# CIN layer kernel on one core: joined makes and splits, one more split tile, a ring of eight

## Chip, cores, metric

One Trainium2 chip, one of its cores. The metric is the device time in microseconds (us), median of three runs for the kernel before.

## What is computed

A three-layer compressed interaction network on x of shape (512, 39, 16), in float32. Each of the 16 columns d of x is independent until the last sum, so the kernel calls one column a chunk:

```
h = x
for W, b in ((W0, b0), (W1, b1), (W2, b2)):
    z = einsum('bfd,bgd->bfgd', x, h)
    cur = relu(einsum('bfgd,fgl->bld', z, W) + b)      # l = 128
    h, direct = cur[:, :64], cur[:, 64:]               # last layer: direct = cur
out = concat(directs).sum over d
```

## The kernel before

**Tiles and groups.** For one chunk the products z of a layer are cut into tiles of 128 (f, g) pairs by 512 batch columns: 7 tiles in layer 0 (the pairs of x with itself are folded), 20 in layer 1, 20 in layer 2. Two tiles make a group. A tile is either *native*, a float32 matmul of z with the weights wn, or *split*: z is written as hi + lo in the float32r type, and three float32r matmuls (hi with wh, lo with wh, hi with wl) replace the native one. MIX gives the kind of each group: VV (two split tiles, the lo part made by VectorE), PP (two split tiles, lo by GpSimd), PN (one split by GpSimd, one native), V1 (the single last tile of layer 0, hi and lo packed into one operand). TensorE sums all tiles of a layer into one PSUM bank acc.

**Steps.** The work is a fixed list of 24 steps (STEPS), one group each, run once for each iteration i: steps 0 to 9 are layer 1 of chunk i, steps 10 to 13 the last four groups of layer 2 of chunk i-1, steps 14 to 17 layer 0 of chunk i+1, steps 18 to 23 the first six groups of layer 2 of chunk i. Within layers 1 and 2 group 9 comes ahead of group 8 (steps 8 and 12 are group 9). A_LAST is step 9, B_LAST step 13, C_LAST step 17. Iterations 1 to 12 are hardware loops, the others are written out.

**What each engine does, in this order.**

- VectorE, `make` (L384): z = x times h, both tiles of the group at once (128x1024), h in PSUM. For a V group the product goes to the PSUM tile zv, otherwise to a slot of the ring z. `split` (L397, for V1 L394): lo = zv - hi. It stands one step after the make (two steps after for step 17), and waits for ScalarE's rounding of its group.
- ScalarE, `round_products` (L472): hi = z rounded to float32r, into zh; for PN only the one tile. Between the roundings stand, by the constants LAG, `relu_out(1)` (L482 twice and L486: h for layer 2, and the direct part; it waits until TensorE has finished step 9), `relu_last` (L493) and `relu_out(0)` (L482, L486, waits for step 17), and `copy_x3` (L500). `relu_out(1)` stands ahead of the rounding of step 9 + LAG[1] = 16, `relu_out(0)` ahead of that of step 22, `relu_last` ahead of that of step 20.
- GpSimd, `split_products` (L593): lo = z - hi in place in the ring (zl and z share their memory), one instruction for a group (128x512 for PN, 128x1024 for PP). After step 1 and after step 21 it adds a direct part to the sums (L600, L607).
- TensorE, `group` (L694): the matmuls of a step. Its parts are sorted by kind: native ones first (WHOLE), then those that need hi (HIGH), then those that need lo (LOW), with a wait ahead of each kind. The last matmul increments group_used.
- SyncE loads x for the next chunk as soon as the products that read the old one are made.

Every engine runs its own list in order. The ring z has 12 slots: a make waits until TensorE has used the group 12 steps back. zh has room for 8 groups.

```
        if s == (STEP[2, 0] if number and i in (0, D - 1) else A_LAST + LAG[1]):
            relu_out(1, i, ...)
        ...
        round_products(i, s)
```

Of the kernel before, what the change touches and what calls it, by code (L numbers as in the profile page):

```python
# [22 lines left out]
F32 = mybir.dt.float32  # L23
F32R = mybir.dt.float32r
# [12 lines left out]
TILES = {0: 7, 1: 20, 2: 20}  # L37
RING = 12
HIGHS = 8

LAG = {0: 5, 1: 7, 2: 7}
Q = P // 4
# [6 lines left out]
       1: [VV, PN, PP, PN, VV, PN, PP, PN, PN, PS],  # L49
       2: [PP, PN, VV, PN, PP, PN, VV, PN, PN, PS]}  # L50

# [11 lines left out]
STEADY = 1  # L63
WHOLE, HIGH, LOW = range(3)
assert len(STEPS) % RING == 0 == len(STEPS) % HIGHS

# [51 lines left out]
def zh_at(i, s):  # L118

    slot = (groups_over(i if isinstance(i, int) else STEADY, s) - 1) % HIGHS  # L120
    return slot // 2 * 3 + slot % 2 * 2


SPLIT, NATIVE = {}, {}
for _layer in (0, 1, 2):
    for _t in range(TILES[_layer]):
        _v, _p, _n = MIX[_layer][_t // GROUP]
        assert _v + _p + _n == tiles_of(_layer, _t // GROUP)
        assert _v + _p <= 2 - STEP[_layer, _t // GROUP] % 2
        _to = SPLIT if _t % GROUP < _v + _p else NATIVE  # L130
        _to[_layer, _t] = len(_to)
# [65 lines left out]
def cin_kernel(nc, x3_rows, xr_rows, x_rows, w0a, w0b, w1, w1n, w2, w2n, b, ident_dram, out):  # L197
    with ExitStack() as ctx:
# [15 lines left out]
        zl = sb("zl", [P, RING, GROUP, B], F32R)  # L214
        zh = sb("zh", [P, HIGHS // 2 * 3, B], F32R)
        wh = sb("wh", [P, len(SPLIT), L], F32R)
        wl = sb("wl", [P, len(SPLIT), L], F32R)
        wn = sb("wn", [P, len(NATIVE), L], F32)
        direct01 = sb("direct01", [P, B], F32)
        direct2 = sb("direct2", [P, B], F32)  # L220
        sum01 = sb("sum01", [P, B], F32)
        sum2 = sb("sum2", [P, B], F32)
        bias = sb("bias", [P, 3], F32)
# [6 lines left out]


        stage = xb[1][:].rearrange("p t (a l) -> p (t a) l", l=L)
        x_in = [[sem(f"x_in{k}_{g}") for g in range(5)] for k in range(2)]
# [14 lines left out]

        added01, added2 = sem("added01"), sem("added2")
        blank_ready, cleared, less_ready = sem("blank_ready"), sem("cleared"), sem("less_ready")  # L250
# [103 lines left out]
        def _(dve):  # L354
            def make(i, s, par):

                layer, g, off = STEPS[s]
                v, _, _ = mix(i, s)
                rw, n, slot = P, tiles_of(layer, g), slot_of(i, s)
                over = groups_over(i, s)  # L360
                if layer == 0 and isinstance(i, int) and i < 0 and g == 0:
                    dve.wait_ge(xr_first, 16)
                    dve.wait_ge(x3_ready, 1)
                elif layer == 0:
                    dve.wait_ge(xr_in[g // XLOAD], 16 * (i + 2))
                    if g == 0:
                        dve.wait_ge(x3_ready, i + 2)
                else:

                    nth = (i + off) // 2 if isinstance(i, int) else (i + off - (par + off) % 2) // 2  # L370
                    dve.wait_ge(x_in[(par + off) % 2][g // XLOAD], 16 * (nth + 1))
                    if g == 0:
                        dve.wait_ge(h_ready[layer], 2 * (i + 1))
                if v:
                    if not (isinstance(i, int) and vect_over(i, s) == 1):
                        dve.wait_ge(vect_split, vect_over(i, s) - 1)
                    to = zv[0:rw, 0:n, :]
                else:
                    if not (isinstance(i, int) and over <= RING):
                        dve.wait_ge(group_used, over - RING)  # L380
                    to = z[0:rw, slot, 0:n, :]
                t0 = GROUP * g
                xs = xr if layer == 0 else xb[(par + off) % 2]
                dve.tensor_tensor(to, xs[0:rw, t0:t0 + n, :], h[layer][0:rw, :].unsqueeze(1).to_broadcast([rw, n, B]),  # L384
                                  ALU.mult).then_inc(z_made, 1)

# [14 lines left out]
            def iteration(i, par):  # L401

                split_after = {}
                for s in steps_of(i):
                    make(i, s, par)
                    if mix(i, s)[0]:
                        split_after[s + (2 if s == C_LAST else 1)] = s
                    if s in split_after:
                        split(i, split_after.pop(s))
                for s in split_after.values():  # L410
                    split(i, s)


            dve.memset(sum01[:], 0.0).then_inc(cleared, 1)
            dve.memset(sum2[:], 0.0).then_inc(cleared, 1)
            folded, first = stage_at(0, 0), STEP[0, 0]
# [16 lines left out]
            dve.wait_ge(group_used, groups_over(D - 1, A_LAST))  # L433
            dve.wait_ge(added01, D)
            dve.scalar_tensor_tensor(sum01[H:L, :], acc[1][H:L, :], less[H:L, 1:2], sum01[H:L, :],
                                     ALU.max, ALU.add).then_inc(added01, 1)
            dve.wait_ge(group_used, groups_over(D - 1, B_LAST))
            dve.wait_ge(added2, D - 1)
            dve.scalar_tensor_tensor(sum2[:], acc[2][:], less[:, 2:3], sum2[:], ALU.max, ALU.add).then_inc(added2, 1)
            dve.wait_ge(added2, D)  # L440
            dve.wait_ge(group_used, groups_over(D, B_LAST))
# [10 lines left out]
        def _(act):  # L452
# [21 lines left out]
            def relu_out(layer, i, h_free, group, direct):  # L474

                act.wait_ge(group_used, group)
                if layer == 1:
                    act.wait_ge(added01, i + 1)
                if h_free is not None:
# [9 lines left out]
            def relu_last(i):  # L489

                act.wait_ge(group_used, groups_over(i, B_LAST))
                act.wait_ge(added2, i)
                act.activation(direct2[:], acc[2][:], ACT.Relu, bias=bias[:, 2:3]).then_inc(acc_read[2], 1)  # L493
# [61 lines left out]
        def _(pool):  # L555
# [29 lines left out]
            def split_products(i, s):  # L585

                _, p, _ = mix(i, s)
                rw, slot = P, slot_of(i, s)
                if p == 0:
                    return  # L590
                pool.wait_ge(zh_ready, rounded_over(i, s))
                hi = zh[0:rw, zh_at(i, s):zh_at(i, s) + p, :]
                pool.tensor_tensor(zl[0:rw, slot, 0:p, :], z[0:rw, slot, 0:p, :], hi.bitcast(F32),  # L593
                                   ALU.subtract).then_inc(pool_split, 1)

            def add_last(i):

                pool.wait_ge(acc_read[2], i)
                pool.wait_ge(added2, i)
                pool.tensor_tensor(sum2[:], sum2[:], direct2[:], ALU.add).then_inc(added2, 1)  # L600

            def add_first(i):

                pool.wait_ge(acc_read[1], i + 1)
                pool.wait_ge(acc_read[0], i + 2)
                pool.wait_ge(added01, i + 1)
                pool.tensor_tensor(sum01[:], sum01[:], direct01[:], ALU.add).then_inc(added01, 1)  # L607

            def iteration(i):
                number = isinstance(i, int)  # L610
                for s in steps_of(i):
                    split_products(i, s)
                    if s == 1 and not (number and i < 1):
                        add_first(i - 1)
                    if s == B_LAST + LAG[2] + 1 and not (number and (i < 1 or i == D - 1)):
                        add_last(i)

# [3 lines left out]
            pool.wait_ge(bias_in, 16)  # L621
            pool.wait_ge(cleared, 2)
            pool.tensor_scalar(less[:], bias[:], -1.0, None, ALU.mult).then_inc(less_ready, 1)
# [5 lines left out]
            split_weights(2, W2_ORDER, SPLIT_GROUPS[0] + SPLIT_GROUPS[1])  # L629
            with pool.Fori(0, (D - 4) // 2) as pair:  # L630
                iteration(2 * pair + 1)
                iteration(2 * pair + 2)
# [7 lines left out]
        def _(pe):  # L640
            def group(i, s):
# [42 lines left out]
                for m, (kind, w, zz) in enumerate(parts):  # L684
                    if m == 0 or kind != parts[m - 1][0]:
                        if kind == WHOLE:
                            pe.wait_ge(z_made, groups_over(i, s))
                        elif kind == HIGH:
                            pe.wait_ge(zh_ready, rounded_over(i, s))
                        elif v:  # L690
                            pe.wait_ge(vect_split, vect_over(i, s))
                        else:
                            pe.wait_ge(pool_split, pool_over(i, s))
# [28 lines left out]
            pe.wait_ge(ident_in, 16)  # L722
            pe.wait_ge(added01, D + 1)
            for k in range(B // P):
                mm = pe.transpose(acc[1][:, k * L:(k + 1) * L], sum01[:, k * P:(k + 1) * P], ident[:])
            mm.then_inc(turned, 1)
            for n in range(2):
                pe.wait_ge(added2, D + 1 + n)
                for k in range(half_rows):
# [50 lines left out]
```

## Time and profile before

| | |
|---|---|
| median of 3 runs | 562.68 us (562.1 to 562.74) |
| the profiled execution | 562.94 us, of which the span of its instructions is 561.1 us |
| busy: TensorE matmul | 554.2 us, 99% |
| busy: VectorE | 534.9 us, 95% |
| busy: GpSimd | 514.8 us, 92% |
| busy: ScalarE | 389.7 us, 69% |
| DMA queue q1 | 122.24 MB, 57.3% of 16 engines |
| granted TensorE clock | 1.00 over the whole span |

In the trace a matmul row begins when the matmul starts; its end is modelled, so matmuls overlap in the rows and their pitch is the distance between starts. In rows that merge several instructions, "x2" stands behind the first start and the common length. The text behind an idle time in square brackets names what ended it.

### The profile page before, as it was taken

To read this page: it belongs to the slowest core of one execution; us is meant where nothing else is said; L and a number is where in the kernel's file an instruction comes from. 1 tells how busy PE (TensorE), PEld (TensorE's weight loads), DVE (VectorE), ACT (ScalarE), POOL (GpSimd) and SP (SyncE) were. 2 spreads that over 40 slices of the span, in tenths; PEclk is the share of its full clock that TensorE was granted. 3 is DMA by queue.
4 is the path that set the end of the run, shared out by engine and by line. 5 is a ranking of instruction groups with operands and counts; after the bars stand their busy time and mean duration, and the time that the engine had idled before them with its cause. 6 is when DMAs were issued, how large, how long until landed. Compare 5 with 4: busy or idle time off the path is not lost.

```text
span 561.1 us, 7890 instructions
## 1 busy us (share of the span) xinstructions
PE 554.2 (99%) x2013; PEld 377.5 (67%) x2013; DVE 534.9 (95%) x484; ACT 389.7 (69%) x517; POOL 514.8 (92%) x336
## 2 busy tenths in 40 slices
PE   8989999999999999999999999999999999999997
PEld 3445676766767767677677677776676766767665
DVE  4679999999999999999999999999999999999985
ACT  2354686967769686786967769586786967768553
POOL 2287999999999999999999999999999999999995
PEclk9999999999999999999999999999999999999999
DMA  8994992936729185491927639194581927630001
GB/s 334 423 413 178 425 418 98 355 152 238 285 86 371 65 322 201 179 344 47 364 113 267 257 109 375 40 349 175 204 319 72 369 84 285 220 127 23 2 1 37
DMA packets 21103, 122.41 MB, mean 218 GB/s; under 512 B 2400, under 2 KB 3552, under 8 KB 8928
## 3 DMA queue, kind: packets, MB, share of 16 engines
q1 hardware_dynamic: 21088, 122.24, 57.3%
q8 instruction: 6, 0.10, 0.1%
q14 instruction: 9, 0.07, 0.0%
HBM read 121.70 MB, written 0.52 MB: 218 GB/s over the span
## 4 chain that ended last, share of the span: by engine, by line
PE 92%; DMA 5%; DVE 1%; issue 1%; ACT 0%; SPq 0%; DVEq 0%; ACTq 0%
PE acc L694 92%; DMA xr<-in_xr_rows 5%; DVE z L384 1%; ACT zh L472 0%; DVE zv L384 0%; DVE zh L394 0%; DVE sum L444 0%; PE acc L731 0%; SPq L315 0%; SPq L314 0%; SPq L313 0%; PE h_in L731 0%; SPq L273 0%; ACT xr L551 0%; DVEq L380 0%
## 5 line engine op out<-in xcount | busy, mean ns | idle before, releaser
L593 POOL TENSOR_TENSOR zl<-z,zh 128x512 fp32r<-128x512 f32 (+1 forms) x273 | 460.8, 1724 | 17.8 <-ACT zh L472 16.5
L384 DVE TENSOR_TENSOR z<-xb,h_in 128x1024 f32<-128x1024 f32 x259 | 304.8, 1214 | 11.4 <-issue 5.0
L472 ACT ACTIVATE zh<-z 128x512 fp32r<-128x512 f32 (+1 forms) x273 | 214.6, 796 | 105.1 <-DVE z L384 90.8
L694 PE MATMUL acc<-zh,wh 128*128 128x512 f32 x546 | 280.4, 518 | 1.5 <-DVE zh L394 1.5
L694 PE MATMUL acc<-zh,wl 128*128 128x512 f32 x500 | 196.5, 393 | 0.0
L694 PE MATMUL acc<-zl,wh 128*128 128x512 f32 x531 | 179.5, 394 | 0.0
L694 PE MATMUL acc<-z,wn 128*128 128x512 f32 x334 | 170.3, 591 | 0.0
L694 PEld LDWEIGHTS acc<-zh,wh 128*128 128x128 f32 x546 | 102.6, 188 | 58.8 <-issue 25.7
L694 PEld LDWEIGHTS acc<-zh,wl 128*128 128x128 f32 x500 | 94.0, 188 | 55.1 <-issue 40.6
L694 PEld LDWEIGHTS acc<-zl,wh 128*128 128x128 f32 x531 | 99.4, 188 | 24.0 <-POOL zl L593 0.6
L472 ACT ACTIVATE zh<-zv 128x1024 fp32r<-128x1024 f32 (+1 forms) x91 | 87.2, 958 | 35.2 <-DVE zv L384 32.9
L397 DVE TENSOR_TENSOR zl<-zv,zh 128x1024 fp32r<-128x1024 f32 x76 | 93.0, 1223 | 0.4
L384 DVE TENSOR_TENSOR zv<-xb,h_in 128x1024 f32<-128x1024 f32 x61 | 74.7, 1224 | 0.6
L694 PEld LDWEIGHTS acc<-z,wn 128*128 128x128 f32 x334 | 62.7, 188 | 14.2
L384 DVE TENSOR_TENSOR z<-xr,x3p 128x1024 f32<-128x1024 f32 (+1 forms) x34 | 40.6, 1198 | 3.9 <-DMA xr<-in_xr_rows 3.8
L482 ACT ACTIVATE h_in<-acc,bias 64x512 f32<-64x512 f32 x62 | 40.3, 650 | 4.2 <-PE acc L694 3.0
L694 PE MATMUL acc<-z,xb 128*128 128x512 f32 (+2 forms) x78 | 35.1, 600 | 0.6 <-DVE xb L420 0.3
L580 POOL TENSOR_TENSOR wl<-xb,wh 128x128 fp32r<-128x128 f32 (+1 forms) x23 | 12.5, 578 | 21.6 <-ACT wh L460 21.4
L384 DVE TENSOR_TENSOR zv<-xr,x3p 128x1024 f32<-128x1024 f32 (+1 forms) x30 | 28.7, 956 | 0.1
L694 PEld LDWEIGHTS acc<-z,xb 128*128 128x128 f32 (+2 forms) x78 | 14.2, 189 | 20.9 <-issue 19.7
L486 ACT ACTIVATE direct<-acc,bias 64x512 f32<-64x512 f32 x30 | 20.6, 685 | 0.8
L607 POOL TENSOR_TENSOR sum<-sum,direct 128x512 f32<-128x512 f32 x15 | 19.5, 1301 | 0.0
(36 smaller groups left out, 85.1 us busy)
## 6 DMA issues: line engine op xcount, KB each, us to landing
xb<-in_x_rows SPq DMA_DIRECT2D x80, 1024.0 KB, 5.2
xr<-in_xr_rows SPq DMA_DIRECT2D x15, 1024.0 KB, 5.2
xr<-in_xr_rows SPq DMA_DIRECT2D x16, 768.0 KB, 4.4
x<-in_x_rows SPq DMA_DIRECT2D x16, 256.0 KB, 3.6
xb<-in_w SPq DMA_DIRECT2D x2, 768.0 KB, 12.1
xr<-in_xr_rows SPq DMA_DIRECT2D x2, 512.0 KB, 5.2
xb<-in_w SPq DMA_DIRECT2D x2, 512.0 KB, 10.2
xb<-in_w0a SPq DMA_DIRECT2D x1, 448.0 KB, 5.0
```

Of the source, the lines that this page charges most:

```text
L384: dve.tensor_tensor(to, xs[0:rw, t0:t0 + n, :], h[layer][0:rw, :].unsqueeze(1).to_broadcast([rw, n, B]), ALU.mult).then_inc(z_made, 1)
L397: dve.tensor_tensor(zl[0:rw, slot, :, :], zv[0:rw, :, :], zh[0:rw, zh_at(i, s):zh_at(i, s) + 2, :].bitcast(F32), ALU.subtract).then_inc(ve ...
L472: act.activation(zh[0:rw, zh_at(i, s):zh_at(i, s) + k, :], src, ACT.Copy).then_inc(zh_ready, 1)
L482: act.activation(h[layer + 1][half * H:(half + 1) * H, :], acc[layer][0:H, :], ACT.Relu, bias=bias[0:H, layer:layer + 1]).then_inc(h_ready ...
L486: act.activation(direct, acc[layer][H:L, :], ACT.Relu, bias=bias[H:L, layer:layer + 1]).then_inc(acc_read[layer], 1)
L580: pool.tensor_tensor(wl[:, at:at + many, :], stage[:, s0:s0 + many, :], wh[:, at:at + many, :].bitcast(F32), ALU.subtract).then_inc(w_spli ...
L593: pool.tensor_tensor(zl[0:rw, slot, 0:p, :], z[0:rw, slot, 0:p, :], hi.bitcast(F32), ALU.subtract).then_inc(pool_split, 1)
L607: pool.tensor_tensor(sum01[:], sum01[:], direct01[:], ALU.add).then_inc(added01, 1)
L694: mm = pe.matmul(into[:], w, zz, start=first and m == 0, stop=last and m == len(parts) - 1)
```

## The change

What it does:

- GpSimd splits the groups of two steps with one instruction (128x1536, three tiles) at the pairs of steps 2-3, 6-7, 8-9, 12-13, 18-19 and 22-23, after the rounding of the second (SPLIT_TOGETHER).
- VectorE makes the groups of two steps with one instruction (128x2048) at steps 1-2, 5-6, 18-19 and 21-22, from iteration 1 on (TOGETHER).
- Group 7 of layer 2 (step 11) becomes PP instead of PN: one tile more is split, one less is native.
- Both running sums are one tile pair, added by one GpSimd instruction (128x1024) after step 1.
- The ring z has 8 slots instead of 12; zh has two tiles for each of 8 groups instead of three for two.
- LAG[1] is 5 instead of 7: `relu_out(1)` stands ahead of the rounding of step 14 instead of 16.
- In a PN group TensorE runs the HIGH matmuls ahead of the native one.
- In iteration 0 VectorE splits step 17 right behind its make.

```diff
-RING = 12
+RING = 8
-LAG = {0: 5, 1: 7, 2: 7}
+LAG = {0: 5, 1: 5, 2: 7}
-       2: [PP, PN, VV, PN, PP, PN, VV, PN, PN, PS]}
+       2: [PP, PN, VV, PN, PP, PN, VV, PP, PN, PS]}
-WHOLE, HIGH, LOW = range(3)
+TOGETHER = (1, 5, 18, 21)
+HIGH, WHOLE, LOW = range(3)
+SPLIT_TOGETHER = (2, 6, 8, 12, 18, 22)
...
-    return slot // 2 * 3 + slot % 2 * 2
+    return GROUP * slot
...
-            def make(i, s, par):
+            def make(i, s, par, many=1):
-                over = groups_over(i, s)
+                over = groups_over(i, s + many - 1)
+                if many > 1:
+                    n = many * GROUP
...
-                    to = z[0:rw, slot, 0:n, :]
+                    to = z_rows[0:rw, GROUP * slot:GROUP * slot + n, :]
...
-                                  ALU.mult).then_inc(z_made, 1)
+                                  ALU.mult).then_inc(z_made, many)
...
-                    make(i, s, par)
+                    both = not (isinstance(i, int) and i < 1)
+                    if both and s in TOGETHER:
+                        make(i, s, par, 2)
+                    elif not (both and s - 1 in TOGETHER):
+                        make(i, s, par)
                     if mix(i, s)[0]:
-                        split_after[s + (2 if s == C_LAST else 1)] = s
+                        split_after[s + (1 if s != C_LAST else 0 if isinstance(i, int) and i < 1 else 2)] = s
...
             def split_products(i, s):
-                if p == 0:
+                if p == 0 or s in SPLIT_TOGETHER:
                     return
+                if s - 1 in SPLIT_TOGETHER:
+                    assert mix(i, s - 1) == PP and slot > 0
+                    p, slot, many = p + GROUP, slot - 1, 2
                 pool.wait_ge(zh_ready, rounded_over(i, s))
...
+            def add(i):
+                ...
+                pool.tensor_tensor(sums[:], sums[:], direct[:], ALU.add).then_inc(summed, 1)
...
                 for s in steps_of(i):
                     split_products(i, s)
-                    if s == 1 and not (number and i < 1):
-                        add_first(i - 1)
-                    if s == B_LAST + LAG[2] + 1 and not (number and (i < 1 or i == D - 1)):
-                        add_last(i)
+                    if s == 1 and not (isinstance(i, int) and i < 1):
+                        add(i)
```

## Rows read from the trace of the kernel before

**Rows 1.** Stretch, length, busy us of PE, PEld, DVE, ACT, POOL; clock, DMA share, GB/s.

```profile
300.00:400.00 100.00, 100.00 (x378) 70.60 (x377) 99.71 (x91) 74.42 (x97) 98.05 (x60) 1.00 0.59 218
```

**Rows 2.** The page's chain that ended last, by line.

```profile
PE acc L694 92%; DMA xr<-in_xr_rows 5%; DVE z L384 1%; ACT zh L472 0%; DVE zv L384 0%; DVE zh L394 0%; DVE sum L444 0%; PE acc L731 0%; SPq L315 0%; SPq L314 0%; SPq L313 0%; PE h_in L731 0%; SPq L273 0%; ACT xr L551 0%; DVEq L380 0%
```

**Rows 3.** Timeline of TensorE: start, length, engine, line, operation.

```profile
301.17 0.39 PE L694 MATMUL acc<-zl,wh 128*128 128x512 f32 x1
301.40 0.40 PE L694 MATMUL acc<-zh,wh 128*128 128x512 f32 x1
...
302.77 1.02 PE L694 MATMUL acc<-z,wn 128*128 128x512 f32 x2
...
304.33 0.39 PE L694 MATMUL acc<-zh,wh 128*128 128x512 f32 x1
...
312.49 0.62 PE L694 MATMUL acc<-zl,wh 128*128 128x512 f32 x2
...
318.37 0.63 PE L694 MATMUL acc<-zl,wh 128*128 128x512 f32 x2
...
324.27 0.62 PE L694 MATMUL acc<-zl,wh 128*128 128x512 f32 x2
...
334.67 0.39 PE L694 MATMUL acc<-zl,wh 128*128 128x512 f32 x1
```

**Rows 4.** Timeline of ScalarE in iteration 8.

```profile
299.12 1.76 ACT L472 ACTIVATE zh<-z 128x1024 fp32r<-128x1024 f32 x2 [1.69 <-DVE z L384]
301.39 1.03 ACT L472 ACTIVATE zh<-zv 128x1024 fp32r<-128x1024 f32 x1 [0.51 <-DVE zv L384]
...
303.18 1.33 ACT L482 ACTIVATE h_in<-acc,bias 64x512 f32<-64x512 f32 x2
...
307.48 1.56 ACT L472 ACTIVATE zh<-z 128x1024 fp32r<-128x1024 f32 x2
...
311.78 1.33 ACT L482 ACTIVATE h_in<-acc,bias 64x512 f32<-64x512 f32 x2 [0.22 <-PE acc L694]
...
313.85 1.58 ACT L472 ACTIVATE zh<-z 128x1024 fp32r<-128x1024 f32 x2
```

**Rows 5.** Timeline of VectorE in iteration 8.

```profile
302.45 1.22 DVE L397 TENSOR_TENSOR zl<-zv,zh 128x1024 fp32r<-128x1024 f32 x1
...
304.72 0.69 DVE L384 TENSOR_TENSOR zv<-xr,x3p 128x512 f32<-128x512 f32 x1
305.32 2.35 DVE L384 TENSOR_TENSOR z<-xb,h_in 128x1024 f32<-128x1024 f32 x2
307.70 0.68 DVE L394 TENSOR_TENSOR zh<-zv,zh 32x512 fp32r<-32x512 f32 x1
308.42 1.23 DVE L384 TENSOR_TENSOR zv<-xb,h_in 128x1024 f32<-128x1024 f32 x1
309.68 1.22 DVE L384 TENSOR_TENSOR z<-xb,h_in 128x1024 f32<-128x1024 f32 x1
```

**Rows 6.** GpSimd, 100 to 500 us, by shape: count, busy us, mean ns, idle before.

```profile
L593 POOL TENSOR_TENSOR zl<-z,zh 128x1024 fp32r<-128x1024 f32 x84 | 201.2, 2401 | 8.2 <-ACT zh L472 7.1
L593 POOL TENSOR_TENSOR zl<-z,zh 128x512 fp32r<-128x512 f32 x131 | 166.8, 1293 | 0.0
```

**Rows 7.** Timeline of GpSimd in iteration 8 and at the start of 9.

```profile
314.99 4.90 POOL L593 TENSOR_TENSOR zl<-z,zh 128x1024 fp32r<-128x1024 f32 x3
319.85 1.29 POOL L607 TENSOR_TENSOR sum<-sum,direct 128x512 f32<-128x512 f32 x1
```

**Rows 8.** Timeline of iteration 15, step 18: GpSimd, then the weight load.

```profile
540.08 2.40 POOL L593 TENSOR_TENSOR zl<-z,zh 128x1024 fp32r<-128x1024 f32 x1 [0.46 <-ACT zh L472]
...
542.54 0.30 PEld L694 LDWEIGHTS acc<-zl,wh 128*128 128x128 f32 x2 [0.39 <-POOL zl L593]
```

**Rows 9.** TensorE's longest wait, and the stretch behind it (columns of rows 1).

```profile
41.86 0.47 PE L694 MATMUL acc<-zh,wh 128*128 128x512 f32 x1 [1.52 <-DVE zh L394]
...
42.00:46.00 4.00, 4.00 (x10) 1.84 (x11) 4.00 (x4) 1.99 (x3) 3.79 (x8) 1.00 1.00 358
```

More of the change, by code:

```diff
@@ L128 @@
         assert _v + _p + _n == tiles_of(_layer, _t // GROUP)
-        assert _v + _p <= 2 - STEP[_layer, _t // GROUP] % 2
         _to = SPLIT if _t % GROUP < _v + _p else NATIVE
@@ L214, in cin_kernel @@
         zl = sb("zl", [P, RING, GROUP, B], F32R)
-        zh = sb("zh", [P, HIGHS // 2 * 3, B], F32R)
+        zh = sb("zh", [P, HIGHS * GROUP, B], F32R)
         wh = sb("wh", [P, len(SPLIT), L], F32R)
@@ L218, in cin_kernel @@
         wn = sb("wn", [P, len(NATIVE), L], F32)
[L219 to L222, printed above, removed]
+        direct = sb("direct", [P, 2, B], F32)
+        sums = sb("sums", [P, 2, B], F32)
+        direct01, direct2, sum01, sum2 = direct[:, 0, :], direct[:, 1, :], sums[:, 0, :], sums[:, 1, :]
         bias = sb("bias", [P, 3], F32)
@@ L229, in cin_kernel @@
         zv = pb("zv", [P, 2, B])
+        z_rows = z[:].rearrange("p s k b -> p (s k) b")
+        zl_rows = zl[:].rearrange("p s k b -> p (s k) b")
         stage = xb[1][:].rearrange("p t (a l) -> p (t a) l", l=L)
@@ L247, in cin_kernel @@
         acc_read = {n: sem(f"acc{n}_read") for n in (0, 1, 2)}
-        added01, added2 = sem("added01"), sem("added2")
+        added01, added2, summed = sem("added01"), sem("added2"), sem("summed")
         blank_ready, cleared, less_ready = sem("blank_ready"), sem("cleared"), sem("less_ready")
@@ L359, in make @@
                 rw, n, slot = P, tiles_of(layer, g), slot_of(i, s)
-                over = groups_over(i, s)
+                over = groups_over(i, s + many - 1)
+                if many > 1:
+                    assert slot + many <= RING and n == GROUP == tiles_of(layer, g + 1) and STEPS[s + 1] == (layer, g + 1, off)
+                    assert mix(i, s)[0] == mix(i, s + 1)[0] == 0
+                    n = many * GROUP
                 if layer == 0 and isinstance(i, int) and i < 0 and g == 0:
@@ L364, in make @@
                 elif layer == 0:
-                    dve.wait_ge(xr_in[g // XLOAD], 16 * (i + 2))
+                    for q in range(g // XLOAD, (g + many - 1) // XLOAD + 1):
+                        dve.wait_ge(xr_in[q], 16 * (i + 2))
                     if g == 0:
@@ L370, in make @@
                     nth = (i + off) // 2 if isinstance(i, int) else (i + off - (par + off) % 2) // 2
-                    dve.wait_ge(x_in[(par + off) % 2][g // XLOAD], 16 * (nth + 1))
+                    for q in range(g // XLOAD, (g + many - 1) // XLOAD + 1):
+                        dve.wait_ge(x_in[(par + off) % 2][q], 16 * (nth + 1))
                     if g == 0:
@@ L411, in iteration @@
                     split(i, s)
-            dve.memset(sum01[:], 0.0).then_inc(cleared, 1)
-            dve.memset(sum2[:], 0.0).then_inc(cleared, 1)
+            dve.memset(sums[:], 0.0).then_inc(cleared, 1)
             folded, first = stage_at(0, 0), STEP[0, 0]
@@ L433, in _ @@
             dve.wait_ge(group_used, groups_over(D - 1, A_LAST))
-            dve.wait_ge(added01, D)
+            dve.wait_ge(summed, D - 1)
             dve.scalar_tensor_tensor(sum01[H:L, :], acc[1][H:L, :], less[H:L, 1:2], sum01[H:L, :],
@@ L437, in _ @@
             dve.wait_ge(group_used, groups_over(D - 1, B_LAST))
-            dve.wait_ge(added2, D - 1)
             dve.scalar_tensor_tensor(sum2[:], acc[2][:], less[:, 2:3], sum2[:], ALU.max, ALU.add).then_inc(added2, 1)
-            dve.wait_ge(added2, D)
+            dve.wait_ge(added2, 2)
             dve.wait_ge(group_used, groups_over(D, B_LAST))
@@ L476, in relu_out @@
                 act.wait_ge(group_used, group)
-                if layer == 1:
-                    act.wait_ge(added01, i + 1)
+                if layer == 1 and not (isinstance(i, int) and i < 1):
+                    act.wait_ge(summed, i)
                 if h_free is not None:
@@ L491, in relu_last @@
                 act.wait_ge(group_used, groups_over(i, B_LAST))
-                act.wait_ge(added2, i)
+                act.wait_ge(summed, i)
                 act.activation(direct2[:], acc[2][:], ACT.Relu, bias=bias[:, 2:3]).then_inc(acc_read[2], 1)
@@ L587, in split_products @@
                 _, p, _ = mix(i, s)
-                rw, slot = P, slot_of(i, s)
-                if p == 0:
+                slot, many = slot_of(i, s), 1
+                if p == 0 or s in SPLIT_TOGETHER:
                     return
+                if s - 1 in SPLIT_TOGETHER:
+                    assert mix(i, s - 1) == PP and slot > 0
+                    p, slot, many = p + GROUP, slot - 1, 2
                 pool.wait_ge(zh_ready, rounded_over(i, s))
-                hi = zh[0:rw, zh_at(i, s):zh_at(i, s) + p, :]
@@ L593, in split_products @@
[L593 to L607, printed above, removed]
+                at = zh_at(i, s - many + 1)
@@ new lines, in split_products @@
+                pool.tensor_tensor(zl_rows[:, GROUP * slot:GROUP * slot + p, :], z_rows[:, GROUP * slot:GROUP * slot + p, :],
+                                   zh[:, at:at + p, :].bitcast(F32), ALU.subtract).then_inc(pool_split, many)
+            def add(i):
+                pool.wait_ge(acc_read[0], i + 1)
+                pool.wait_ge(acc_read[1], i)
+                if isinstance(i, int) and i == 1:
+                    pool.wait_ge(added01, 1)
+                    pool.wait_ge(added2, 1)
+                else:
+                    pool.wait_ge(acc_read[2], i - 1)
+                    pool.wait_ge(summed, i - 1)
+                pool.tensor_tensor(sums[:], sums[:], direct[:], ALU.add).then_inc(summed, 1)
@@ L621, in _ @@
             pool.wait_ge(bias_in, 16)
-            pool.wait_ge(cleared, 2)
+            pool.wait_ge(cleared, 1)
             pool.tensor_scalar(less[:], bias[:], -1.0, None, ALU.mult).then_inc(less_ready, 1)
@@ L629, in _ @@
             split_weights(2, W2_ORDER, SPLIT_GROUPS[0] + SPLIT_GROUPS[1])
-            with pool.Fori(0, (D - 4) // 2) as pair:
+            iteration(1)
+            iteration(2)
+            with pool.Fori(1, (D - 4) // 2) as pair:
                 iteration(2 * pair + 1)
@@ L685, in group @@
                     if m == 0 or kind != parts[m - 1][0]:
-                        if kind == WHOLE:
+                        if kind == HIGH:
+                            pe.wait_ge(zh_ready, rounded_over(i, s))
+                        elif kind == WHOLE and m == 0:
                             pe.wait_ge(z_made, groups_over(i, s))
-                        elif kind == HIGH:
-                            pe.wait_ge(zh_ready, rounded_over(i, s))
+                        elif kind == WHOLE:
+                            pass
                         elif v:
@@ L722, in _ @@
             pe.wait_ge(ident_in, 16)
-            pe.wait_ge(added01, D + 1)
+            pe.wait_ge(added01, 2)
             for k in range(B // P):
@@ L727, in _ @@
             for n in range(2):
-                pe.wait_ge(added2, D + 1 + n)
+                pe.wait_ge(added2, 3 + n)
                 for k in range(half_rows):
```

1 line of the change is left out of this document (removed).

## The prediction

> **What bounds the kernel now.** I read the busy times by engine first. In 300 to 400 us TensorE is busy all the time, VectorE for 99.7 and GpSimd for 98 of 100 us, ScalarE for 74 [rows 1]: three engines have almost the same load, and ScalarE alone has room. The chain that ended last puts 92% on the matmuls of L694 [rows 2], so in the steady part TensorE waits for nobody. Its timeline gives the period: the last matmul of step 9 starts at 301.17 in iteration 8 and at 334.67 in iteration 9, so 33.50 us an iteration [rows 3]. What the sums of busy time don't show is the order. Every engine runs a list, and the lists are tied by relu_out, which waits for TensorE. I therefore followed one iteration through four timelines, with the end of step 9 on TensorE as time zero (301.17 + 0.39 = 301.56 [rows 3]). All "+" times below count from it.
>
> **What the parts save.** The split tile: a PN group has a pitch of 304.33 - 302.77 = 1.56 us on TensorE, a VV group, with the same six matmuls as PP, 302.77 - 301.40 = 1.37 [rows 3]. Group 7 of layer 2 runs 16 times: 16 x 0.18 (to the nearer PP value of 1.38) = 2.9 us off TensorE. The HIGH parts ahead of the native one change no count; I take nothing, between 0.02 us a group either way, the jitter of the pitches.
>
> VectorE: two tiles cost 1.13 from start to start (2.35 for two, less a length of 1.22), one tile 305.32 - 304.72 = 0.60 [rows 5], so 0.53 a tile and 0.07 an instruction. Four joined makes save 0.3 us an iteration, of an engine whose period would be a bit below TensorE's. Nothing comes out at the end from it. A joined make lasts 1.22 + 2 x 0.53 = 2.28 us, and its first group is rounded 1.07 us later than now.
>
> GpSimd: a tile alone takes 1.293 us, two take 2.401 [rows 6]: 1.108 a tile. A triple therefore takes 3.51 us from start to end. Two singles and a double in a row lead to the next start in 319.85 - 314.99 = 4.86 us [rows 7] where their lengths sum to 4.99, so starts come 0.04 before ends. Now an iteration has 11 singles, 7 doubles and two adds (like singles): 11 x 1.25 + 7 x 2.36 + 2 x 1.26 = 32.8 us. After it has 4 singles, 2 doubles, 6 triples and one double add: 5.0 + 4.7 + 20.8 + 2.4 = 32.9 us. The joining pays for the extra tile and no more.
>
> **What the parts cost: the wait that moves.** Now relu_out(1) runs at 303.18, behind the rounding of step 15, and TensorE has ended step 9 long before. With LAG[1] = 5 it stands behind the rounding of step 13, which ends at 299.12 + 1.76 = 300.88 [rows 4], and must wait for step 9 to end at 301.56. Queued behind it on ScalarE is the rounding of step 14, a VV group, and VectorE's split of step 14 needs that rounding; behind the split stand all later makes. In numbers:
>
> - relu_out starts at +0.03 (the same wait before relu_out(0) cost that) and takes 313.85 - 311.78 = 2.07 us; the rounding of step 14 takes 1.03 [rows 4]; VectorE starts the split of step 14 at +3.15. Now it starts at +0.89 (302.45).
> - From there to the make of step 18 it is 305.32 - 302.45 = 2.87 [rows 5]: +6.02. The joined make ends at +8.30. Two roundings take 1.57 with 0.03 ahead [rows 4]: +9.90. GpSimd starts its triple 0.08 later (now step 22 is split at 314.99 [rows 7], its rounding begun at 313.85; that takes the 1.03 of step 14 or a little more) and ends 3.51 later: +13.49. TensorE loads the first lo weights 0.06 after that (542.54 after 540.08 + 2.40 [rows 8]): +13.55.
> - TensorE wants them at 312.49 - 301.56 = +10.93 [rows 3], less the 0.18 saved at step 11: +10.75. **It waits 2.80 us.**
>
> Nothing can absorb this, for the chain starts and ends on TensorE within the iteration: however far ahead VectorE was, it is brought back to +3.15. Rows 8 show such a wait in small (0.39 us), where relu_out(1) of iteration 15 stands right ahead of step 18.
>
> The delay goes on. The joined make holds VectorE 0.53 x 2 longer than one make, so the split of step 17 starts at +8.33, the make of step 20 0.72 later and that of 21-22 another 1.26 later [rows 5], +10.31, and ends at +12.59. Round step 21 (0.64), relu_out(0) (2.07) and two roundings (1.58): +16.93, the triple +17.01 to +20.52, the weights of step 22 at +20.58. TensorE is there 318.37 - 312.49 = 5.88 after step 18 [rows 3], at +19.43: **1.15 us more.** GpSimd now has no pause: triple, single of step 1, double add, triple of 2-3, that is 3.47 + 1.25 + 2.36 + 3.51 = 10.59 after +17.01, +27.60, weights at +27.66. TensorE comes 324.27 - 318.37 = 5.90 after step 22, at +26.48: **1.18 us more.** From there it is 335.06 - 324.27 = 10.79 to the end of step 9 [rows 3], in which I find the splits of 6-7 and 8-9 in time. The period is 27.66 + 10.79 = 38.45 us against 33.50, 4.95 more.
>
> **The rest.** RING = 8 alone costs nothing: VectorE makes step 18 at 305.32 while TensorE is in step 12, begun at 304.33 [rows 3, 5], six groups back, and with the new wait it is closer. SyncE's loads follow the makes, at most one joined make later, and have an iteration to land. The double add sits in the third term above. In iteration 0 the wait of 1.52 us for the split of step 17 [rows 9] goes; what is late next is the first triple of 2-3, so I credit 0.8, between 0 and 1.5. In iteration 15 step 18 has relu_out(1), a joined make, two roundings and a triple in a chain again: joined make and triple add 1.07 + 0.53 + 1.11 to a chain that is 0.2 us late already: 2.8 more.
>
> **The sum,** against the profiled execution's own 562.94 us (0.26 above the median): 14 periods from iteration 1 to 15 at 4.95 = 69.3; + 2.8; - 0.8; - 0.3 for step 11 in the last two iterations: + 71.0, 633.9 us; by the median 634.
>
> **Rivals.**
>
> - *The forecast's first wait alone, 602 us.* The second and third depend on ScalarE and GpSimd carrying their delay on. If TensorE came late enough at step 22, 2.80 - 0.18 = 2.6 x 14 + 2.8 = 39 us stay. Against it: the two terms use measured lengths only. 6 in 100.
> - *The other side, 558.5 us.* All three engines are near full [rows 1], and the change takes instructions from two and 0.18 us from the third. If relu_out(1) found step 9 done and VectorE over 2.3 us ahead of need, TensorE would save 2.9 us and the 1.5 us of rows 9: 562.9 - 4.4. It decides at the lead of TensorE's lo parts over the splits of 18-19: above 2.8 us this happens; the rows give -2.8. 5 in 100. The Trainium skill, Perfetto Trace Analysis, Optimizing Scalar/DVE Operations, says that larger operations can raise throughput if the engine is saturated; by that rule this rival is the outcome, while the trace agrees only in the 0.07 us an instruction.
> - *The clock falls, 654 us.* In the trace TensorE waits 1.52 us once, and the clock stays at 1.00 [rows 9]; now a wait of 2.8 us comes in each iteration. If as long a stretch behind it runs at half clock, its matmuls take 1.4 us more, x 14 = 20 us. Nothing in the rows shows a fall. 5 in 100. The Trainium skill, TensorE: Matmul & The Clock Gate, HAM oscillation, tells of kernels whose clock falls again and again because each burst of matmuls is followed by a wait; by it this rival would hold, and no wait as long as 2.8 us stands in this trace to test it.
> - *No change,* the saving eaten by a small wait: 2 in 100.
>
> The forecast has 82 in 100. Its terms may each be off by 0.3 us, times 14 is 4 us a term; I put the range at 612 to 650. Faster by over 0.2% (about what a measurement can tell): 0.05; within: 0.02; slower: 0.93.
>
> **What the profile after would show.** A period near 38.4 us; TensorE busy about 87% in the middle, with waits for GpSimd's zl at steps 18, 22 and 2, the first the longest; h_in rows of ScalarE between the roundings of steps 13 and 14, starting 0.03 after step 9 ends; VectorE idle some 5 us an iteration, most of it ahead of the split of step 14. I am wrong if that split starts less than 3 us after the end of step 9, or if TensorE waits at step 18 for less than 2 us; right in kind but not in size if steps 22 or 2 show no wait. A granted clock under 1.00 would bring the clock rival in.

## The result and the profile after

The changed kernel takes 637.85 us (636.32 to 639.62, six runs) against 562.49 us: 1.134 times as long, 95% interval 1.132 to 1.136. The prediction was 634, in a range of 612 to 650. The profiled execution took 639.62 us, with a span of 637.8; 76.7 us more than the one before, by the executions' own times as by the spans (637.8 - 561.1). It was the slowest of the six.

The busy times of 100 us in the middle, columns as in [rows 1]:

```profile
300.00:400.00 100.00, 90.33 (x328) 61.27 (x327) 84.85 (x67) 66.02 (x87) 83.15 (x35) 0.98 0.56 205
```

No engine is full any more. TensorE fell from 100 to 90, VectorE from 99.7 to 85, GpSimd from 98 to 83. A kernel that gets slower while all its engines get idler has lost overlap: the engines wait for each other, and none of them is the bound. The page's chain says the same, now divided over everybody where it was 92% TensorE [rows 2]:

```profile
PE 38%; issue 19%; POOL 17%; ACT 12%; DVE 11%; DMA 1%; ACTq 1%; DVEq 0%; POOLq 0%; SPq 0%
```

The list of waits names the links: who waited, for whom, us in total, times, longest.

```profile
POOL zl L606 <- ACT zh L482: 87.3, 59, 3.5
...
DVE zl L405 <- ACT zh L482: 64.3, 14, 4.7
PEld acc L707 <- POOL zl L606: 63.5, 72, 3.2
ACT h_in L492 <- PE acc L707: 48.7, 16, 3.4
```

Fourteen waits of VectorE's split for ScalarE, 4.6 us each, one an iteration. The timeline of ScalarE in iteration 8 shows what stands ahead of them (to be read beside [rows 4]):

```profile
334.62 1.76 ACT L482 ACTIVATE zh<-z 128x1024 fp32r<-128x1024 f32 x2 [1.20 <-DVE z L392]
339.81 1.33 ACT L492 ACTIVATE h_in<-acc,bias 64x512 f32<-64x512 f32 x2 [3.43 <-PE acc L707]
341.16 0.68 ACT L496 ACTIVATE direct<-acc,bias 64x512 f32<-64x512 f32 x1
341.87 1.03 ACT L482 ACTIVATE zh<-zv 128x1024 fp32r<-128x1024 f32 x1
...
352.41 0.63 ACT L482 ACTIVATE zh<-z 128x512 fp32r<-128x512 f32 x1 [1.23 <-DVE z L392]
352.95 1.31 ACT L492 ACTIVATE h_in<-acc,bias 64x512 f32<-64x512 f32 x2
354.28 0.68 ACT L496 ACTIVATE direct<-acc,bias 64x512 f32<-64x512 f32 x1
354.99 1.58 ACT L482 ACTIVATE zh<-z 128x1024 fp32r<-128x1024 f32 x2
```

ScalarE ends the rounding of step 13 at 336.38, then stands 3.43 us in relu_out(1) until TensorE has ended step 9. The rounding of step 14, whose product was ready at 336.85, comes at 341.87. VectorE in the same stretch, against [rows 5]:

```profile
335.63 1.22 DVE L392 TENSOR_TENSOR zv<-xr,x3p 128x1024 f32<-128x1024 f32 x1
336.97 1.22 DVE L392 TENSOR_TENSOR z<-xr,x3p 128x1024 f32<-128x1024 f32 x1
342.93 1.22 DVE L405 TENSOR_TENSOR zl<-zv,zh 128x1024 fp32r<-128x1024 f32 x1 [4.74 <-ACT zh L482]
344.07 1.21 DVE L392 TENSOR_TENSOR z<-xr,x3p 128x1024 f32<-128x1024 f32 x1
...
345.80 2.28 DVE L392 TENSOR_TENSOR z<-xb,h_in 128x2048 f32<-128x2048 f32 x1
...
350.09 2.29 DVE L392 TENSOR_TENSOR z<-xb,h_in 128x2048 f32<-128x2048 f32 x1
```

ScalarE's relu_last comes to stand late as well. It reads out the bank that step 18 fills, and TensorE waits for it there (the 0.52 us in the lines of TensorE below):

```profile
348.11 1.58 ACT L482 ACTIVATE zh<-z 128x1024 fp32r<-128x1024 f32 x2 [0.62 <-DVE z L392]
349.60 0.67 ACT L503 ACTIVATE direct<-acc,bias 128x512 f32<-128x512 f32 x1
```

GpSimd ("x2" is a triple and the single behind it), and TensorE from the end of step 9 to the same point an iteration later, against [rows 7] and [rows 3]:

```profile
349.83 4.71 POOL L606 TENSOR_TENSOR zl<-z,zh 128x1536 fp32r<-128x1536 f32 x2 [0.98 <-ACT zh L482]
356.71 4.75 POOL L606 TENSOR_TENSOR zl<-z,zh 128x1536 fp32r<-128x1536 f32 x2 [2.16 <-ACT zh L482]
361.41 2.41 POOL L619 TENSOR_TENSOR sums<-sums,direct 128x1024 f32<-128x1024 f32 x1
363.76 4.77 POOL L606 TENSOR_TENSOR zl<-z,zh 128x1536 fp32r<-128x1536 f32 x2
```

```profile
338.85 0.80 PE L707 MATMUL acc<-zl,wh 128*128 128x512 f32 x1
...
349.48 0.39 PE L707 MATMUL acc<-zh,wh 128*128 128x512 f32 x1
350.39 0.49 PE L707 MATMUL acc<-zh,wh 128*128 128x512 f32 x1 [0.52 <-ACT direct L503]
...
351.20 0.39 PE L707 MATMUL acc<-zh,wl 128*128 128x512 f32 x1
353.35 0.73 PE L707 MATMUL acc<-zl,wh 128*128 128x512 f32 x2 [1.77 <-POOL zl L606]
...
360.26 0.73 PE L707 MATMUL acc<-zl,wh 128*128 128x512 f32 x2 [0.77 <-POOL zl L606]
...
367.33 0.73 PE L707 MATMUL acc<-zl,wh 128*128 128x512 f32 x2 [0.93 <-POOL zl L606]
...
377.40 0.80 PE L707 MATMUL acc<-zl,wh 128*128 128x512 f32 x1
```

The period is 377.40 - 338.85 = 38.55 us. TensorE waits for GpSimd at steps 18, 22 and 2. Since the ends of matmuls are modelled, the starts say more than the brackets: from the end of step 9 (338.85 + 0.80 = 339.65) the lo parts of step 18 start at +13.70, those of step 22 at +20.61, those of step 2 at +27.68, in the prediction's count +13.55, +20.58 and +27.66.

### The profile page after: what moved, and what is told of

The parts are those of the page before. It is cut to its first block, busy times and chain, and to the rows that moved or that the text cites. A ratio compares the mean times of both kernels' runs of the same rounds, so it can differ in the third digit from the quotient of the medians.

```text
span 637.8 us, 7696 instructions
## 1 busy us (share of the span) xinstructions
PE 585.2 (92%) x2029; PEld 387.4 (61%) x2029; DVE 531.5 (83%) x423; ACT 389.5 (61%) x517; POOL 518.5 (81%) x231
## 4 chain that ended last, share of the span: by engine, by line
PE 38%; issue 19%; POOL 17%; ACT 12%; DVE 11%; DMA 1%; ACTq 1%; DVEq 0%; POOLq 0%; SPq 0%
PE acc L707 37%; POOL zl L606 12%; DVE z L392 8%; ACT zh L482 5%; POOL sums L619 5%; ACT h_in L492 4%; ACT direct L496 2%; DVE zv L392 2%; DVE zh L402 1%; DMA xb<-in_w0b 1%; POOL wl L590 1%; PE acc L717 0%; ACTq L480 0%; ACT wh L470 0%; DVEq L388 0%
## 5 line engine op out<-in xcount | busy, mean ns | idle before, releaser
L606 POOL TENSOR_TENSOR zl<-z,zh 128x1536 fp32r<-128x1536 f32 (+2 forms) x182 | 465.3, 2583 | 87.3 <-ACT zh L482 87.3
L392 DVE TENSOR_TENSOR z<-xb,h_in 128x1024 f32<-128x1024 f32 (+1 forms) x199 | 300.9, 1536 | 21.1 <-PE acc L707 14.6
L707 PE MATMUL acc<-zl,wh 128*128 128x512 f32 x547 | 257.4, 530 | 38.1 <-POOL zl L606 38.1
L707 PE MATMUL acc<-zh,wh 128*128 128x512 f32 x562 | 227.0, 404 | 7.2 <-ACT direct L503 7.2
L707 PE MATMUL acc<-zh,wl 128*128 128x512 f32 x516 | 206.6, 400 | 0.0
L707 PE MATMUL acc<-z,wn 128*128 128x512 f32 x302 | 162.3, 620 | 0.0
L707 PEld LDWEIGHTS acc<-zh,wh 128*128 128x128 f32 x562 | 108.7, 193 | 70.3 <-ACT zh L482 29.3
L707 PEld LDWEIGHTS acc<-zh,wl 128*128 128x128 f32 x516 | 99.4, 193 | 23.3 <-issue 0.5
L492 ACT ACTIVATE h_in<-acc,bias 64x512 f32<-64x512 f32 x62 | 40.1, 647 | 49.5 <-PE acc L707 48.7
L707 PEld LDWEIGHTS acc<-z,wn 128*128 128x128 f32 x302 | 59.0, 195 | 13.5
L619 POOL TENSOR_TENSOR sums<-sums,direct 128x1024 f32<-128x1024 f32 x15 | 36.0, 2397 | 0.0
## 6 DMA issues: line engine op xcount, KB each, us to landing
xb<-in_w SPq DMA_DIRECT2D x2, 768.0 KB, 11.7
```

Of the source, the lines that this page charges most:

```text
L492: act.activation(h[layer + 1][half * H:(half + 1) * H, :], acc[layer][0:H, :], ACT.Relu, bias=bias[0:H, layer:layer + 1]).then_inc(h_ready ...
L606: pool.tensor_tensor(zl_rows[:, GROUP * slot:GROUP * slot + p, :], z_rows[:, GROUP * slot:GROUP * slot + p, :], zh[:, at:at + p, :].bitcas ...
L619: pool.tensor_tensor(sums[:], sums[:], direct[:], ALU.add).then_inc(summed, 1)
L707: mm = pe.matmul(into[:], w, zz, start=first and m == 0, stop=last and m == len(parts) - 1)
```

## The experiments

All times are against runs of the kernel before on the same chip, 562.5 to 562.9 us in the three sets. "+" times count from the end of step 9 on TensorE, as in the prediction.

**1. The changed kernel with LAG[1] back at 7.**

```diff
-LAG = {0: 5, 1: 5, 2: 7}
+LAG = {0: 5, 1: 7, 2: 7}
```

> The changed kernel with LAG[1] back at 7, all else as changed. Theory (a chain in series that starts where relu_out(1) waits for step 9): that chain is gone, and what is left is the one that starts with relu_out(0) behind step 17: 2.10 us of relu, two roundings 1.58, 0.14, then triple, single, double add, triple on GpSimd (3.47 + 1.25 + 2.36 + 3.51), 0.06 for the weights: the lo parts of step 2 at 14.47 us after step 17 where TensorE comes at 12.52. Period 33.32 + 1.95 = 35.3 us, time about 588 us, the split of step 14 about 1.2 us behind the start of the make of step 15, and TensorE waits at steps 22 and 2 but not at 18. Rival (the joined splits and makes cost most of it wherever relu_out(1) stands): 610 us or more. Rival (LAG[1] is all of it): 560 us.

Measured: 591.76 us, ratio 1.051 (1.049 to 1.053). The theory's period came out (35.3 us), its time was 4 us short (588). One constant gives back 46 of the 75 us. VectorE's split of step 14 starts 1.5 us before the end of step 9, not 3.3 us behind it. TensorE waits at 22 and 2, and comes to the lo parts of step 18 without waiting.

**2. The kernel before with LAG[1] = 5.**

```diff
-LAG = {0: 5, 1: 7, 2: 7}
+LAG = {0: 5, 1: 5, 2: 7}
```

> The kernel before with LAG[1] = 5 alone. Theory: the split of step 14 starts 3.29 us after TensorE ends step 9, as in the changed kernel; from there, by single makes and splits, the lo parts of step 18 come at 10.9 (no wait, TensorE comes at 10.93), those of step 22 at 18.2 against 16.8, those of step 2 at 24.2 against 22.7: period 35.0 us, time about 583 us. Rival (LAG[1] explains all of the 75 us by itself): 637 us. Rival (the place of relu_out(1) is harmless without the joins): 562.5 us.

Measured: 585.63 us, ratio 1.040 (1.039 to 1.042), period 35.06. VectorE's timeline at step 14 of iteration 8 has a new wait for ScalarE:

```profile
311.69 1.22 DVE L384 TENSOR_TENSOR zv<-xr,x3p 128x1024 f32<-128x1024 f32 x1
312.82 1.21 DVE L384 TENSOR_TENSOR z<-xr,x3p 128x1024 f32<-128x1024 f32 x1
315.58 1.22 DVE L397 TENSOR_TENSOR zl<-zv,zh 128x1024 fp32r<-128x1024 f32 x1 [1.55 <-ACT zh L472]
```

But it isn't the chain that I expected. The last matmul of step 9, then ScalarE:

```profile
311.82 0.39 PE L694 MATMUL acc<-zl,wh 128*128 128x512 f32 x1
```

```profile
312.46 1.33 ACT L482 ACTIVATE h_in<-acc,bias 64x512 f32<-64x512 f32 x2
313.81 0.68 ACT L486 ACTIVATE direct<-acc,bias 64x512 f32<-64x512 f32 x1
314.52 1.03 ACT L472 ACTIVATE zh<-zv 128x1024 fp32r<-128x1024 f32 x1
```

TensorE has ended step 9 at 312.21, and relu_out(1) starts at 312.46 without a wait, as soon as the rounding of step 13 is done; over the whole trace relu_out waits for TensorE for 1.3 us, where in the changed kernel it waits for 48.7. What holds VectorE up here is the 2.06 us that relu_out(1) itself takes ahead of the rounding of step 14. VectorE has no other wait in this iteration, and it was busy for 99.7 of 100 us before [rows 1]: 33.4 us of work and 1.55 of waiting are the 35.06, all but 0.1. So the period came out as expected, but by VectorE's own list and not by a chain from the end of step 9.

The constant alone costs 23 us here, the other parts alone 29 (experiment 1); together 75, not 52. I expected no wait at step 18 (+10.9); TensorE waited there until +11.7, since GpSimd was busy with its split of step 16, begun late, right ahead of that of step 18. The period doesn't hang on it.

**3. LAG[1] = 6 in the changed kernel: the wait one step further on.**

```diff
-LAG = {0: 5, 1: 5, 2: 7}
+LAG = {0: 5, 1: 6, 2: 7}
```

> The changed kernel with LAG[1] = 6: relu_out(1) stands ahead of the rounding of step 15 instead of 14. Theory (what costs is that VectorE's split of step 14 needs the rounding queued behind relu_out(1)): step 15 is split by GpSimd, VectorE runs on, and the time falls to that of LAG[1] = 7, 590 to 593 us, with a period near 35.3. Rival (what costs is the wait for step 9 anywhere in front of step 16): near 638 us.

Measured: 591.49 us, ratio 1.052 (1.050 to 1.054), the time of LAG[1] = 7. ScalarE, then VectorE, of iteration 8:

```profile
311.61 1.03 ACT L482 ACTIVATE zh<-zv 128x1024 fp32r<-128x1024 f32 x1 [0.51 <-DVE zv L392]
314.55 1.32 ACT L492 ACTIVATE h_in<-acc,bias 64x512 f32<-64x512 f32 x2 [1.90 <-PE acc L707]
```

```profile
311.70 1.22 DVE L392 TENSOR_TENSOR z<-xr,x3p 128x1024 f32<-128x1024 f32 x1
312.84 1.22 DVE L405 TENSOR_TENSOR zl<-zv,zh 128x1024 fp32r<-128x1024 f32 x1
...
317.22 2.29 DVE L392 TENSOR_TENSOR z<-xb,h_in 128x2048 f32<-128x2048 f32 x1 [1.43 <-PE acc L707]
```

relu_out(1) still waits 1.90 us for TensorE, but now one rounding later, and VectorE's split no longer stands behind it. So the wait for step 9 is not the cost; what is queued behind it is. (The 1.43 us ahead of the joined make is a wait for its slots in the ring of eight; see 8.)

**4. The join of 18-19 undone.**

```diff
-SPLIT_TOGETHER = (2, 6, 8, 12, 18, 22)
+SPLIT_TOGETHER = (2, 6, 8, 12, 22)
```

> The changed kernel, steps 18 and 19 split one by one, the other five joins kept. The prediction added three waits of TensorE (2.80 at step 18, 1.15 at 22, 1.18 at 2). If each is a cost of its own, 1.6 us an iteration go with the join and the wait at step 18: about 614 us. If only the last link of the chain counts (GpSimd can't start step 22 before ScalarE has rounded 23, and that comes from the make of 21-22 and relu_out(0), not from GpSimd's split of 18), the wait at step 18 shrinks to about 1.3 us, those behind it grow by as much, the period stays at 38.56 us and the time at 637 to 638 us.

Measured: 637.88 us, ratio 1.133 (1.131 to 1.135): no change. From the end of step 9 (339.25 here) the lo parts of step 18 start 1.65 us earlier, at +12.05, and TensorE waits that much longer at step 22, where they start at +20.61 as ever (TensorE in iteration 8):

```profile
351.30 0.73 PE L707 MATMUL acc<-zl,wh 128*128 128x512 f32 x2
...
359.86 0.73 PE L707 MATMUL acc<-zl,wh 128*128 128x512 f32 x2 [2.40 <-POOL zl L606]
```

The wait at step 18 was the longest of the three, and taking nearly all of it away was worth nothing. The three waits are one delay, seen at three places.

**5. No joined makes.**

```diff
-TOGETHER = (1, 5, 18, 21)
+TOGETHER = ()
```

> The changed kernel with no joined make (TOGETHER empty), the joined splits kept. Theory: the make of 18-19 and that of 21-22 stand in the chain. Without them the rounding of step 21 ends at about 12.4 us after step 9 instead of 13.3, all behind it comes 0.9 earlier: period 37.7 us, about 12 us less, 625 us, although VectorE runs 0.3 us an iteration more. Rival (joined makes are not on the chain, or save): 638 us or more.

Measured: 622.79 us, ratio 1.106 (1.104 to 1.108), period 37.56. The joined makes, meant to relieve VectorE, cost 1 us an iteration in the changed kernel: they stand in the chain, and VectorE, idle for 15 of 100 us there, had no use for the time they save.

**6. The waits filled.**

```diff
+FILL = {18: 8, 22: 4}
...
+                    if m == 3 and s in FILL and not (number and (i < 1 or i > D - 2)):
+                        if s == 18:
+                            pe.wait_ge(acc_read[1], i + 1)
+                        for _ in range(FILL[s]):
+                            pe.matmul(acc[1][:], w, zz, start=True, stop=True)
```

> The changed kernel, with matmuls that nobody reads in two of TensorE's waits: eight (1.8 us) ahead of the lo parts of step 18 and four (0.9 us) ahead of those of step 22, into acc[1], which is free there. The output is unchanged. In the changed kernel the waits are followed by stretches at the lower granted clock in 10 of 14 iterations. Theory (those stretches fall mostly into the waits that follow, and only two of them reach the lo parts of step 2 late): the clock stays at 1.00, all periods come out at 38.55 us, and the time goes down by only 1 to 3 us, to 635 to 637 us. Rival (the clock costs what it takes from the matmuls, half of its slow stretches, some 20 us): 615 to 620 us.

Measured: 638.22 us, ratio 1.136 (1.134 to 1.138), mean granted clock 0.996 against 0.965 in the profiled execution of the changed kernel. All 14 periods are 38.55 to 38.69 us, those of the changed kernel 38.53 to 39.28. The time itself, expected at 635 to 637 us, did not go down: the intervals overlap. The clock is not where the 75 us are.

**7. The extra tile without any join,** with LAG[1] = 7. The double add, the ring of eight and the HIGH parts ahead of the native one are still in it.

```diff
-TOGETHER = (1, 5, 18, 21)
+TOGETHER = ()
-SPLIT_TOGETHER = (2, 6, 8, 12, 18, 22)
+SPLIT_TOGETHER = ()
```

> The changed kernel with no joined make, no joined split and LAG[1] = 7: the extra split tile, the one double add and the ring of eight remain. Theory: GpSimd has 10 single and 8 double splits and the double add, 12.5 + 18.8 + 2.4 = 33.7 us an iteration, above TensorE's 33.32; the chain from step 17 over relu_out(0), splits 22, 23, 1, the add and split 2 gives 33.75. Period 33.8 us (34.2 if GpSimd still stands idle before step 16), time 567 to 573 us. Rival (the extra tile brings its 0.18 us an iteration): 560 us.

Measured: 571.49 us, ratio 1.017 (1.015 to 1.018), period 34.2. GpSimd is now the bound: it is busy for 98.8 of 100 us in the middle, and its one wait in iteration 8 is of 0.41 us. That the extra tile does this is worked out from lengths (a tile more is 1.11 us, the double add 0.16 less); the order of the HIGH parts was not tried by itself. The 0.18 us taken off TensorE are not to be had, and the joins don't win them back: with them, at the same LAG[1], it is 591.8.

**8. Four joined splits, off the chain behind relu_out(0),** with LAG[1] = 7.

```diff
-SPLIT_TOGETHER = (2, 6, 8, 12, 18, 22)
+SPLIT_TOGETHER = (6, 8, 12, 18)
```

> The changed kernel with LAG[1] = 7 and joined splits only at 6-7, 8-9, 12-13 and 18-19, not at 2-3 and 22-23, which stand in the chain behind relu_out(0); makes joined as changed. Theory: of the 35.3 us with all six joins, that chain loses 0.6 (one rounding less ahead of step 22) and 1.1 us (the triple of 2-3), less two instructions of 0.13: 33.75 us, time 567 to 569 us. Rival (the joined makes hold the chain up as well): 575 us or more.

Measured: 587.01 us, ratio 1.043 (1.042 to 1.045), period 35.0 and not 33.75. This expectation failed. TensorE at steps 8 and 12 of iteration 8:

```profile
309.69 0.72 PE L707 MATMUL acc<-zl,wh 128*128 128x512 f32 x2 [0.50 <-POOL zl L606]
...
315.52 0.72 PE L707 MATMUL acc<-zl,wh 128*128 128x512 f32 x2
```

The first group of a joined split gets its lo part a tile later (1.1 us); at step 8 the room was 0.9 us even before the change, and the double add takes another 1.1 ahead of it. I had looked only at the joins behind relu_out(0). The same kernel with single makes was to tell this from the makes that wait 27.8 us for slots of the ring:

> The run with LAG[1] = 7 and four joined splits (587.0 us, period 35.0, not the 33.75 expected), now with no joined make. Theory formed on its trace: the joined splits of 8-9 and 12-13 end 0.6 and 0.3 us after TensorE wants the lo parts of their first group, so GpSimd's list from split 22 to split 12-13 sets the period, and joined makes have no part in it: 586 to 588 us. Rival (VectorE, whose joined make of 18-19 waits for its slot in the ring of eight, 27.8 us in all, holds it up): 575 us or less.

Measured: 585.50 us, ratio 1.040 (1.039 to 1.042), period 34.99. The joined makes and their waits for the ring have next to no part in it: 1.5 us of 24. Against experiment 7, which has the same parts but no join, four joined splits cost 14 us.

**9. The ring of eight alone,** in the kernel before (RING = 8).

> The kernel before with a ring of 8 slots instead of 12 and nothing else. Theory: VectorE never stands more than six groups ahead, so no make waits for its slot: 562.5 us, the same within 0.2%. Rival (the ring throttles VectorE and with it GpSimd): over 564 us and waits of the makes for TensorE.

Measured: 562.24 us, ratio 0.9993 (0.9983 to 1.0002). No cost there. In the changed kernel, where joined makes ask for two slots at once, a ring of twelve was not tried.

**10. Step 17 split at once in iteration 0,** in the kernel before.

```diff
-                        split_after[s + (2 if s == C_LAST else 1)] = s
+                        split_after[s + (1 if s != C_LAST else 0 if isinstance(i, int) and i < 1 else 2)] = s
```

> The kernel before with one part of the change alone: in iteration 0 VectorE splits step 17 right behind its make, ahead of the make of step 18 that waits for ScalarE. Theory: the one wait of TensorE of 1.52 us goes; TensorE starts iteration 1 up to 1.5 us earlier, GpSimd's splits of steps 2 and 8 in iteration 1 then have less room (they end 0.3 to 0.8 us ahead of need), so 1.0 to 1.5 us less in all: 561.4 to 561.9 us against 562.9. Rival (what was hidden behind the wait takes its place): 562.9.

Measured: 561.37 us, ratio 0.9981 (0.9972 to 0.9990), 1.1 us less. Of the parts tried by themselves it is the one that gains, and with it this is the fastest version of all.

## Why the prediction was right, and where not

**The wait that moves** was right in the links that set the period. The split of step 14 starts at +3.28 (forecast 3.15; relu_out(1) began 0.16 us behind the end of step 9, not 0.03), the make of 18-19 at +6.15 (6.02), the triple of 22-23 at +17.06 (17.01), the lo parts of step 2 at +27.68 (27.66); period 38.55 against 38.45. Experiments 1 and 3 show the cause: LAG[1] = 6 or 7 takes the chain away in the changed kernel. Experiment 2 shows only its middle part: LAG[1] = 5 makes VectorE's split wait for ScalarE in the kernel before as well, but with no wait for step 9 ahead of it, and that costs 23 us and not 46.

**One of its own signs of being wrong came true.** TensorE was to wait at step 18 for 2.80 us, and for no less than 2. It waits 1.77 by the bracket, 1.92 by the starts (353.35 - 351.20, less a pitch of 0.23). The lo parts were there as forecast; TensorE was late, at +11.78 and not +10.75. The prediction let ScalarE delay VectorE and GpSimd only, but TensorE's first matmul of step 18 waits for it too: it starts 0.91 us behind the last one of step 17 (349.48 to 350.39), when relu_last has ended (349.60 + 0.67). That this did not spoil the time is no merit of the step: the wait at step 18 has no part in the period, as the next point says.

**The reading of the three waits was wrong,** though the sum was not. The text gave step 18 a cost of its own ("It waits 2.80 us", "nothing can absorb this") and added 1.15 and 1.18. Experiment 4 took away 1.65 us of the first and changed nothing. The period is fixed by one path: relu_out(1), rounding 14, VectorE's split 14, makes 16, 17, 18-19, split 17, makes 20 and 21-22, rounding 21, relu_out(0), roundings 22 and 23, GpSimd's triple, single, add and triple of 2-3, TensorE from step 2 to 9. GpSimd's split of 18-19 and TensorE's step 18 are no links of it. The sum came out right since its last term was counted from the end of step 9 and not from the wait before it. The rival with 602 us rested on the same mistake, that the first wait could remain alone.

**Joined makes:** "Nothing comes out at the end" was right as to a gain; that they stand in the chain was in the working, and experiment 5 prices them at 1.0 us an iteration. **Joined splits** pay on GpSimd what was worked out: a triple took 3.46 to 3.50 us (forecast 3.51), the double add 2.35 from start to start (2.36). Added one after the other, the parts come to 9 us for the extra tile and what goes with it, 14 for four joined splits, 2 for the joined makes, 4 for the other two joined splits and 46 for LAG[1]. The order matters: at LAG[1] = 5 the joined makes cost 15 us.

**The terms.** Fourteen periods came to 72.4 us more, not 69.3: 0.1 us an iteration in the links (most of it on TensorE from step 2 to the end of step 9, 10.87 us and not 10.79), and 1.4 from two iterations of 39.28 and 39.25 us, where the clock was low for longest. The tail from iteration 15 on took 2.4 us more, 2.5 forecast. Ahead of iteration 1 a gain of 0.8 was credited, and the profiled execution lost 1.9. In that execution the first weights landed 1.4 us later (VectorE adds them at 9.24 us, before at 7.83, in the other traces of changed kernels at 7.66 to 8.91), and the clock was low early on; experiment 10 shows that the wait of [rows 9] does go for 1.1 us.

**The clock rival** was right that the clock falls and wrong on the price. In iteration 7 the stretches around the wait at step 18 show it (columns of rows 1):

```profile
312.00:315.00 3.00, 1.24 (x5) 0.71 (x5) 3.00 (x3) 1.76 (x3) 3.00 (x2) 0.97 0.94 350
315.00:318.40 3.40, 3.40 (x7) 2.04 (x8) 3.40 (x3) 3.31 (x5) 1.23 (x2) 0.53 0.90 347
318.40:322.00 3.60, 3.60 (x16) 2.60 (x15) 3.60 (x4) 2.53 (x4) 3.60 (x2) 1.00 0.63 257
```

After the wait the granted clock is at its lower level of 1.2 GHz, in 10 of 14 iterations of this trace. The matmuls lose some 1.6 us each time (3.40 us at 0.53), but TensorE would have waited at steps 22 and 2 anyway, and most of the loss comes out of those waits. How much depends on where the waits stand: in experiment 4, with one long wait at step 22, six iterations took 38.77 to 38.99 us and the others 38.53. The Trainium skill's page TensorE: Matmul & The Clock Gate, HAM oscillation, describes kernels whose clock falls behind each wait between bursts; the trace agrees that it falls (0.53 in the stretch above), and the fall cost 1.4 us over the fourteen periods; experiment 6 found no gain in keeping the clock up. The page Perfetto Trace Analysis, Optimizing Scalar/DVE Operations, lets larger operations raise throughput on a saturated engine; before the change VectorE and GpSimd were near full (99.7 and 98 of 100 us), and still larger operations made the kernel slower: the joined makes by 15 us (experiment 5), four joined splits by 14 (experiments 7 and 8). The same section adds that breaking instructions up may let work complete sooner where VectorE or ScalarE isn't saturated but causes bubbles on others: experiment 5 does that, with VectorE busy for 85 of 100 us, and the trace agrees.

## What to carry to other kernels

When a wait is moved in an engine's list, look at what is queued behind it and which engine needs that next: one rounding further on, the same wait cost 46 us less. Joining two instructions saves a fixed part (here 0.07 us on VectorE, 0.14 on GpSimd, 2 x 1.25 - 2.36) and delays the first half by the length of the second (0.5 to 1.1 us a tile), so it only pays where the first consumer has that room. Don't add up the waits of the last engine in the chain: find the path that closes on itself, and change one link to see whether it is one. And when an experiment gives the time that was expected, look in its trace for the wait that was expected too: in experiment 2 it wasn't there.

## Not expected of the hardware

The clock fell behind waits with 1.8 us of idle TensorE (2.2 us between starts of matmuls) in the changed kernel. In the profiled execution of the one without joined makes, with 1.79 us of idle at step 18, it stayed up through all the steady part (mean 0.997), yet two other executions of the same kernel had 0.963 and 0.967. They took 623.01 and 621.14 us, those at 0.997 took 622.56 and 623.06, so there too the fall cost nothing that can be seen. What decides stays open.

In iterations written out rather than looped, ScalarE starts later after a wait: its roundings begin 0.09 us after the make they wait for from iteration 13 on before the change (518.13 to 518.22), and 0.03 in the looped ones (283.07 to 283.10). Why was not tried.
